# Attention order in a two-layer kernel: the output set behind the third score matmul, the shifted queries inside a phase's last step, the output eviction ahead of the last exponential

## The diff under test

TensorE issues the output set of the step before after the third score matmul and the first half of the second maximum tile, and no longer ahead of both. In the last step of a phase the shifted queries of the next phase are issued ahead of the third score matmul and taken by ScalarE ahead of the third exponential, where both stood after the fourth. The eviction of PV stands ahead of the fourth exponential of a phase's first step, where it stood behind it. The order of the ST banks follows.

```diff
@@ st_order (order of the ST banks)
-            for aa in ORDER[k % 2]:
+            for m, aa in enumerate(ORDER[k % 2]):
+                if k == KT - 1 and m == 2 and p + 1 < PHASES:
+                    yield "shift", p + 1, 0, 0
                 yield "exp", p, k, aa
             if (p, k) == VEC_AT:
                 yield "vec", 0, 0, 0
-        if p + 1 < PHASES:
-            yield "shift", p + 1, 0, 0
@@ TensorE
             scores(p, k, maps[1])
             if more:
                 max_scores(n, 1)
-            if s:
-                outputs(*divmod(s - 1, KT))
+            if k == KT - 1 and p + 1 < PHASES:
+                shifted_queries(p + 1)
             scores(p, k, maps[2])
             if more:
                 max_scores(n + 1, 0)
+            if s:
+                outputs(*divmod(s - 1, KT))
             scores(p, k, maps[3])
             if more:
                 max_scores(n + 1, 1)
             if (p, k) == VEC_AT:
                 turn_vectors()
-            if k == KT - 1 and p + 1 < PHASES:
-                shifted_queries(p + 1)
@@ ScalarE
-                for aa in ORDER[k % 2]:
+                for m, aa in enumerate(ORDER[k % 2]):
+                    if k == KT - 1 and m == 2 and p + 1 < PHASES:
+                        take_shifted(p + 1)
+                    if p and k == 0 and m == 3:
+                        evacuate(p - 1)
                     exponentials(p, k, aa)
-                if p and k == 0:
-                    evacuate(p - 1)
                 if (p, k) == VEC_AT:
                     take_vectors()
-            if p + 1 < PHASES:
-                take_shifted(p + 1)
```

## What the kernel has to compute

```python
# x: (2, 1024, 128); 16 heads, each with two score maps of depth 4
scores = jnp.einsum('bhqd,bhkd->bhqk', q, k)          # 2 x 32 maps of 1024 x 1024
probs = jax.nn.softmax(scores, axis=-1).reshape(b, H, 2, s, s)
w = probs[:, :, 0] - lam * probs[:, :, 1]
attn = jnp.einsum('bhqk,bhkd->bhqd', w, v)
```

## The kernel as it stood

| what | before |
|---|---|
| time, median of 3 runs | 1282.84 us (1278.05 to 1283.1) |
| time of the profiled execution | 1284.92 us, span 1283.1 us |
| busy: PE, DVE, ACT, POOL | 79%, 73%, 60%, 16% |
| maxima, line 1407, VectorE | 512 of 1221 ns, 608.7 us busy |
| exponentials, line 1121, ScalarE | 1024 of 601 ns, 539.6 us busy |
| output sets, line 743, TensorE | 2048 matmuls, 273.7 us busy |
| query casts, line 1114, ScalarE | 32, the first at 69.2 us, the last at 763.7 us: 22.4 us a phase |
| output sets in mid-phase, starts | 417.79, 420.35, 422.91 us: 2.56 us a step |

### Its profile

One profiled execution on the slowest core, in us unless ns is written; L12 is line 12 of the kernel. 1 busy time (PEld: TensorE's weight loads), 2 busy tenths in 40 slices (PEclk: granted clock), 3 DMA queues, 4 the chain that ended last, 5 costly groups with the idle time before them and its releaser, 6 DMA issues.

```text
span 1283.1 us, 18625 instructions
## 1 busy us (share of the span) xinstructions
PE 1011.9 (79%) x6184; PEld 416.6 (32%) x6185; DVE 930.7 (73%) x1420; ACT 765.3 (60%) x1563; POOL 210.8 (16%) x207
## 2 busy tenths in 40 slices
PE   6688888888888888888888887359999382968990
PEld 2212222222222222222222223345666271545660
DVE  6888888888888888888888884725555469373334
ACT  2267788777777878787877775324444451531333
POOL 7300000000000000000000000351222223054562
PEclk9589999999999999999999998559999785878995
DMA  4479910000000000000000001911111210001433
GB/s 139 159 190 214 158 32 13 10 4 13 13 1 14 13 11 3 14 13 1 14 13 1 1 1 42 319 59 28 36 33 34 72 35 1 1 29 36 120 88 99
DMA packets 76818, 66.59 MB, mean 52 GB/s; under 512 B 9387, under 2 KB 66112, under 8 KB 76744
## 3 DMA queue, kind: packets, MB, share of 16 engines
q1 hardware_dynamic: 70647, 53.91, 17.5%
q0 software_dynamic: 6096, 11.71, 3.1%
HBM read 34.93 MB, written 33.04 MB: 53 GB/s over the span
## 4 chain that ended last, share of the span: by engine, by line
PE 49%; ACT 19%; DVE 17%; issue 8%; POOL 4%; DMA 2%; SPq 1%; DVEq 0%; POOLq 0%; ACTq 0%
PE PVp L743 19%; ACT E L1121 15%; PE ST L733 10%; DVE mx L1407 7%; PE SM L864 6%; PE SM L1035 3%; POOL xslots L584 3%; PE ST L1045 2%; PE SM L691 2%; DVE XS L1488 1%; PE PVp L881 1%; ACT PVs L1100 1%; ACT Q L1114 1%; DVE U L1646 1%; DVE stats L1473 1%
## 5 line engine op out<-in xcount | busy, mean ns | idle before, releaser
L1407 DVE TENSOR_REDUCE mx<-SM 128x1 f32<-128x1024 f32 x512 | 608.7, 1221 | 97.7 <-PE SM L691 92.9
L1121 ACT ACTIVATE E<-ST 128x512 f32<-128x512 f32 x1024 | 539.6, 601 | 147.8 <-PE ST L733 147.8
L733 PE MATMUL ST<-Q,KG 64*128 64x512 bf16 x1024 | 315.2, 383 | 61.8 <-ACT E L1121 30.5
L691 PE MATMUL SM<-KG,QG 64*128 64x512 bf16 x1024 | 331.1, 392 | 9.5 <-DVE mx L1407 8.7
L743 PE MATMUL PVp<-E,Vw 128*32 128x512 f32 x2048 | 273.7, 606 | 33.9 <-ACT PVs L1100 20.6
L584 POOL DMA_INDIRECT xslots<-XI,idx x64 | 63.5, 993 | 835.0 <-DVE idx L1560 816.3
L733 PEld LDWEIGHTS ST<-Q,KG 64*128 64x128 bf16 x1024 | 73.8, 94 | 370.8 <-ACT E L1121 312.7
L691 PEld LDWEIGHTS SM<-KG,QG 64*128 64x128 bf16 x1024 | 73.0, 94 | 65.4 <-DVE mx L1407 55.3
L743 PEld LDWEIGHTS PVp<-E,Vw 128*32 128x32 f32 x2048 | 41.4, 108 | 114.1 <-ACT E L1121 93.8
L1642 DVE TENSOR_TENSOR A<-SM,B 128x512 f32<-128x512 f32 x39 | 27.0, 692 | 69.5 <-PE SM L864 69.5
L1227 ACT ACTIVATE A<-A 128x512 f32<-128x512 f32 x39 | 24.6, 632 | 78.3 <-DVE A L1642 78.3
(11 more groups left out here) (311 smaller groups left out, 1109.3 us busy)
## 6 DMA issues: line engine op xcount, KB each, us to landing
xslots<-XS SPq DMA_DIRECT2D x4, 2064.0 KB, 34.8
xslots<-XS SPq DMA_DIRECT2D x1, 3096.0 KB, 11.6
QG<-qrows SPq DMA_DIRECT2D x64, 48.0 KB
KG<-krows SPq DMA_DIRECT2D x64, 48.0 KB
XE<-xslots SPq DMA_DIRECT2D x39, 64.5 KB, 1.8
VF<-xslots SPq DMA_DIRECT2D x16, 129.0 KB, 2.3
orows<-XS POOLq DMA_DIRECT2D x4, 512.0 KB, 7.6
W1A<-in_W1a SPq DMA_DIRECT2D x8, 256.0 KB, 6.7
```

The lines of the kernel that those rows point to most:

```text
L691: ins = pe.matmul(SM[n % 2][:, C * h:C * (h + 1)], QG[g % GB][r, P * qt:P * (qt + 1)], KG[g % GB][r, aa % 2, C * h:C * (h + 1)], start=Tru ...
L733: pe.matmul(bank[:], KG[g % GB][r, aa % 2, P * k:P * (k + 1)], Q2[p % 2][r, :], start=True, stop=True).then_inc(st_ready, 1)
L1121: act.activation(E[s % NE][:, aa, :], ST[n % 3][:], ACT.Exp).then_inc(st_taken, 1)
L1407: dve.reduce_max(mx[p % 2][:, m // 4, aa:aa + 1], SM[n % 2][:], AX).then_inc(sm_taken, 1)
```

## Forecast, written ahead of the run

A loop through the second maximum tile's buffer bounds the attention step at 3.03 us against 2.56; a phase goes from 22.4 to about 24.5 us, plus 2.1 over 31 phases, plus 65: 1348 us, 8 in 10 between 1322 and 1366.

## Timing with the edit

The edit cost 4.8% of the run time.

| what | before | after |
|---|---|---|
| time, median | 1282.97 us (1278.05 to 1285.07, 4 runs) | 1344.76 us (1343.74 to 1346.59, 4 runs) |
| ratio, with its 95% interval | | 1.0483 [1.0468, 1.0498] |
| span of the profiled execution | 1283.1 us | 1341.9 us |
| first and last query cast (line 1114) | 69.2, 763.7 us: 22.40 us a phase | 69.4, 827.4 us: 24.45 us a phase |
| last copy of outputs (line 1107) | 788.9 us | 851.6 us |

The kernel became 61.8 us slower. In the profiled executions the attention stage ends 851.6 - 788.9 = 62.7 us later. The 3.9 us are taken for scatter of single executions; no run shows their cause.

A forecast was written before the change was run, and what follows sets the result against it.

The forecast's parts named there:

- ring: Attention step, through the second maximum tile's buffer, output set between its halves: 3.03 us a step against 2.56.
- the second term: Attention step: 0.30 us from the released matmul (first half of the second maximum tile) to the output set.
- VectorE's own two maxima: Attention step, if the first half's wait did not bind: about 2.46 us, kernel about 1215 us; chance of faster 0.07.
- ScalarE's loop: Attention step, changed order: hand-over, matmul to output set, the set, fourth score and its exponential; about 2.4 us.
- The gain at the boundary: Phase boundary: query cast and eviction come to lie beside other work, leaving perhaps 0.3 us of about 1.9.
- slack before the ring's wait: TensorE at a phase boundary: spare time given as reason that shifted queries and turned outputs leave perhaps 0.3 us.

## Review

### Why the prediction was right

**The main cause.** Moving the output set behind the third score matmul also put it between the two halves of the second maximum tile of a step. With two tile buffers, the first half waits for the maximum two tiles back; TensorE then runs the set (1.00 us) before the second half, and only then can VectorE take the next maximum (1.23 us). This loop of waits, or ring, takes 3.06 us, against a step of 2.56 us before. It sets the steps in the middle of a phase; the step with the shifted queries and the one with the turned outputs are filled by other work and took as long, 3.05 and 3.06 us. Maximum tiles are computed in 246 of the 256 steps. A phase of eight steps becomes 24.45 us long against 22.40, which is 63.5 us over 31 phases, and the kernel 61.8 us slower.

**The direction and the loop.** The prediction summed this ring to 3.03 us from rows of the kernel before: 0.05 from the end of a maximum to the first half, 0.30 to the output set, 1.00 for the set, 0.45 from the second half to the maximum and 1.23 for the maximum. The chain of waits after the change runs through just these pieces, at 3.06 us; the second term measured 0.32. Three runs show that the ring is the cause. With the set one place further up, ahead of the first half and still behind the third score matmul, the step was 2.40 us and the kernel took 1235.74 us, 46 us less than the kernel before. With all orders of the changed kernel kept and the maximum cut to half its columns, the step was 2.52 us and the kernel took 1227.07 us. With the set moved alone, in the kernel before, the step was 3.06 us and the kernel took 1351.55 us.

**The rival, that VectorE's own two maxima bound the step.** The prediction named this as the way to a faster kernel, near 1215 us, and gave a faster kernel 7 in 100. It needs the first half not to wait. In the changed kernel it does wait: it starts 0.05 us behind the maximum in mid-phase, with VectorE idle 0.70 us before each pair. The rival's step does appear with the set one place further up: 2.39 us for two maxima without a gap between them. Its price was too low all the same. The prediction put two maxima at 2.46 us and ScalarE's loop, in the changed order, at about 2.4. With the changed order and halved maxima that loop measured 2.52 us: the sum had left out the 0.14 us from the start of the third score matmul to that of the first half behind it. So with VectorE out of the way the kernel still took 1227.07 us, not 1215. The forecast did not rest on this term.

**The gain at the boundary.** The prediction expected the moved query cast and the eviction to lie beside other work and left 0.3 us of the 1.9 by which a phase exceeds eight steps. It was 0.0: 24.45 us are eight steps of 3.06. The reason given, that TensorE has slack before the ring's wait, fits the trace: in mid-phase TensorE waits 0.25 us for ScalarE and 0.28 us for VectorE in each step, and in the steps with the shifted queries and the turned outputs, which are no longer, its matmuls do not wait for VectorE at the first half. The boundary is the term that was mis-sized most. These two moves do pay by themselves: with the set left in its old place they made the kernel 1267.1 us against 1281.55 (the median of the kernel before in that comparison), with 1.39 us left at the boundary. With the set moved as well they gave less, 1344.76 us against 1351.55.

**The sum.** Predicted were 1348 us, plus 65; measured 1344.76, plus 61.8. A phase was to be about 24.5 us and was 24.45. That this is so close is partly luck: 0.3 us too much at the boundary and 0.03 us too little in each of eight steps nearly cancel.

**The repeating gap.** The Trainium skill, Perfetto Trace Analysis, section Optimization Strategy, says that the same gap repeating on the engine that should be saturated can mean that there is not enough SBUF or PSUM for the next tile. This trace agrees in part: VectorE's gap of 0.70 us comes back in mid-phase, and the first half of the tile that ends it started at 427.66 us, 0.05 us after its buffer came free. But in the gap itself (428.74 to 429.43) no tile is being read; one buffer is free again, and the other is half filled while TensorE is still at the output set until 428.98. Here the gap went away with the order alone, without a third buffer; what a third buffer would do was not measured.

### What to carry to other kernels

Before an operation is moved in an engine's list, look at what stands on either side of its new place: if the two neighbours are parts of one tile that another engine waits for, the moved operation becomes a term of that tile's loop. Here one place decided between 1344.76 and 1235.74 us. Sum each loop through a buffer (release, refill with all that stands between in program order, use) and take the longest as the step; busy shares do not show it, as TensorE was 79% busy both times. Test the parts of a combined change alone, since here two moves that gain 14.5 us by themselves were hidden under a third that costs 70 us by itself.

### What was not expected of the hardware and the schedule

- Work at a phase boundary cost what the bounding loop left no room for. The same shifted queries, turned outputs and eviction added 0.0 us a phase when VectorE's ring bound the step at 3.06 us, 0.72 us when the step was 2.52 (maxima halved), and 1.76 us when it was 2.40 (the set one place further up).
- A maximum of 1024 columns takes 1219 ns and one of 512 columns 687 ns, so 532 ns for 512 columns, 1.04 ns a column. If the time is linear in the columns, which two sizes can't show, about 155 ns do not depend on them. Maxima in a row overlap a little: six took 7.16 us, 1.19 us each. The Trainium skill, VectorE: DVE Perf Modes, gives a clock of 0.96 GHz (Specifications) and only the 1x rate for a reduction (The perf-mode tier table). An estimate from these, at one column a clock, is 512 / 0.96 = 533 ns, and the trace agrees with its 532.
